# Expert rows in units of 64 instead of blocks of 128, in the mixture-of-experts stage of a vision block

### What does this kernel compute?

```python
logits = t @ gate_w.T + gate_b                      # t: 1024 x 192, gate_w: 8 x 192
top_val, top_idx = jax.lax.top_k(logits, 2)
score = jax.nn.softmax(top_val, axis=-1)
cw = zeros((T, 8)).at[arange(T)[:, None], top_idx].add(score)
for e in range(8):
    he = gelu(t @ w1[e].T + b1[e])                  # w1[e]: 768 x 192
    ye = he @ w2[e].T + b2[e]                       # w2[e]: 192 x 768
    out = out + cw[:, e:e + 1] * ye
return x + out                                      # then a last layer norm
```

### Which lines change?

Expert rows are dealt out in units of 64. A block still has 128 rows, but consists of two units, each with its own expert; the worst case is 39 units, or 20 blocks. Each unit has its own load from DRAM. For the up products the weights of a unit are the stationary operand in pieces of 64 columns, which write partitions 0 to 63 or 64 to 127 of PSUM, and the unit's 64 rows are the moving one: 48 matmul calls per block in place of 12. For the down products each unit's 64 rows are stationary and write their own half of the partitions: 12 calls in place of 6. The first matrix is copied for both units (VectorE for the first, ScalarE for the second), and the second matrix is copied for the second unit (half by each of the two). VectorE adds the bias of the up products and writes to SBUF, and ScalarE does one Gelu over 768 elements per partition. The row in DRAM is 194 words in place of 208, with one score and one target row; GpSimd writes a second copy of the normed row for it. VectorE takes each block's result one block later in its own order than before.

```diff
-RW = D + 2 * E
+RW = D + 2
+UR = 64
 XB = 4
-BLOCKS = (2 * T + E * (P - 1)) // P
+UNITS = (2 * T + E * (UR - 1)) // UR
+BLOCKS = (UNITS + 1) // 2
...
+        w1c = big[:, 0:4 * WU].rearrange("p (b u n) -> p b u n", b=2, u=2)
+        o = 4 * WU
+        hid = big[:, o:o + 2 * HID].rearrange("p (b m q) -> p b m q", b=2, m=MH)
+        w2c = big2[:, 0:2 * MH * D].rearrange("p (b m d) -> p b m d", b=2, m=MH)
...
+        def w2_part(k):
+            return slice(k * MH // 2, (k + 1) * MH // 2)
+
+        def unit_part(u):
+            return slice(u * UR, (u + 1) * UR)
...
             def load_rows(i, b):
-                first = sp.value_load(tab_row[0:1, bass.ds(i, 1)], min_val=0, max_val=E * RS)
-                sp.dma_start(xg[:, b], rows_in[bass.ds(first, P)]).then_inc(s_xg[b], 16)
+                for u in range(2):
+                    first = sp.value_load(tab_row[0:1, bass.ds(2 * i + u, 1)], min_val=0, max_val=E * RS)
+                    sp.dma_start(xg[unit_part(u), b], rows_in[bass.ds(first, UR)]).then_inc(s_xg[b], 16)
...
+                if t >= TG:
+                    pool.wait_ge(*scattered(pair_of(t - TG)))
+                steps.done(nc.gpsimd.tensor_scalar(xd[:, u, 1, 0:D], rs[:, u], mv[:, u, 0:1], rstd[:, u, 0:1],
+                                                   ALU.subtract, ALU.mult))
...
+            def stage_second(i, b):
+                e = act.value_load(tab_e[0:1, bass.ds(2 * i + 1, 1)], min_val=0, max_val=E - 1)
+                nc.scalar.activation(w1c[:, b, 1], w1s[:, bass.ds(e, 1)].rearrange("p o n -> p (o n)"), ACT.Copy
+                                     ).then_inc(s_w1c[1], 1)
+
+            def stage_w2(i, b, downs=None):
+                e = act.value_load(tab_e[0:1, bass.ds(2 * i + 1, 1)], min_val=0, max_val=E - 1)
+                if downs is not None:
+                    act.wait_ge(s_down, downs)
+                nc.scalar.activation(w2c[:, b, w2_part(1)], w2s[:, bass.ds(e, 1), w2_part(1)].rearrange("p o m d -> p (o m) d"),
+                                     ACT.Copy).then_inc(s_w2c[1], 1)
+
             def gelu(i, b):
-                e = act.value_load(tab_e[0:1, bass.ds(i, 1)], min_val=0, max_val=E - 1)
-                act.wait_ge(s_up, i + 1)
-                for m in range(MH):
-                    ins = nc.scalar.activation(hid[:, b, m], up_bank(b, m), ACT.Gelu,
-                                               bias=b1s[:, bass.ds(e, 1), m:m + 1].rearrange("p o n -> p (o n)"))
-                ins.then_inc(s_hid, 1)
+                act.wait_ge(s_sum, i + 1)
+                nc.scalar.activation(hid[:, b], hid[:, b], ACT.Gelu).then_inc(s_hid, 1)
 
             nc.scalar.activation(warm_act[:], minus_half[:, 0:1], ACT.Gelu)
             act.wait_ge(s_tab, 1)
             act.wait_ge(s_wmoe, 16 * N_WMOE)
-            act.wait_ge(s_b1s, 1)
+            stage_second(0, 0)
+            stage_second(1, 1)
+            stage_w2(0, 0)
             turn(0, 0)
             turn(1, 1)
-            with act.Fori(0, (BLOCKS - 3) // 2) as j:
+            for i in range(2):
+                gelu(i, i)
+                stage_second(i + 2, i)
+                turn(i + 2, i)
+                stage_w2(i + 1, 1 - i, i if i > 0 else None)
+            with act.Fori(1, (BLOCKS - 2) // 2) as j:
                 for k in range(2):
                     gelu(2 * j + k, k)
+                    stage_second(2 * j + (k + 2), k)
                     turn(2 * j + (k + 2), k)
-            for i in range((BLOCKS - 3) // 2 * 2, BLOCKS - 1):
+                    stage_w2(2 * j + (k + 1), 1 - k, 2 * j + k)
...
+            def expert(unit):
+                return dve.value_load(tab_e[0:1, bass.ds(unit, 1)], min_val=0, max_val=E - 1)
+
+            def stage_first(b, e):
+                nc.vector.tensor_copy(w1c[:, b, 0], w1s[:, bass.ds(e, 1)].rearrange("p o n -> p (o n)")).then_inc(s_w1c[0], 1)
+
+            def add_bias(i, b, es):
+                dve.wait_ge(s_up, i + 1)
+                for u, e in enumerate(es):
+                    sums = ps[:, 2 + 2 * b:4 + 2 * b, 0:MH // 2 * P].rearrange("p r (m q) -> p m r q", q=P)[:, :, :, unit_part(u)]
+                    to = hid[:, b, :, unit_part(u)].rearrange("p (m r) q -> p m r q", r=2)
+                    bias = b1s[:, bass.ds(e, 1)].rearrange("p o (m r) -> p (o m) r", r=2)
+                    ins = nc.vector.tensor_tensor(to, sums, bias.unsqueeze(3).broadcast_to([P, MH // 2, 2, UR]), ALU.add)
+                ins.then_inc(s_sum, 1)
+
+            def take_y(i, b, xb, es, k, added=None):
+
                 if added is not None:
                     dve.wait_ge(s_add[xb], added)
                 dve.wait_ge(s_down, i + 1)
-                nc.vector.tensor_scalar(tok_g[:, xb], xg[:, xb, bass.ds(e + (D + E), 1)].bitcast(I32),
+                nc.vector.tensor_scalar(tok_g[:, xb], xg[:, xb, D + 1:RW].bitcast(I32),
                                         cst[:, C_TOK + TG + xb:C_TOK + TG + xb + 1], None, ALU.min)
-                nc.vector.tensor_tensor(yb[:, xb], ps[:, 6 + b, 0:D], b2s[:, bass.ds(e, 1)].rearrange("p o n -> p (o n)"),
-                                        ALU.add).then_inc(s_y_biased, 1)
+                for u, e in enumerate(es):
+                    rows = unit_part(u)
+                    ins = nc.vector.tensor_tensor(yb[rows, xb], ps[rows, 6 + b, 0:D],
+                                                  b2s[rows, bass.ds(e, 1)].rearrange("p o n -> p (o n)"), ALU.add)
+                ins.then_inc(s_y_biased, 1)
                 dve.wait_ge(s_y_biased, k)
-                nc.vector.tensor_tensor(yb[:, xb], yb[:, xb], xg[:, xb, bass.ds(e + D, 1)].broadcast_to([P, D]),
-                                        ALU.mult).then_inc(s_y, 1)
-
-            stage_w1(0, 0)
-            stage_w1(1, 1)
-            for i in range(XB):
-                dve.wait_ge(s_up, i + 1)
-                stage_w1(i + 2, i % 2)
-                take_y(i, i % 2, i, i + 1)
+                nc.vector.tensor_scalar(yb[:, xb], yb[:, xb], xg[:, xb, D:D + 1], None, ALU.mult).then_inc(s_y, 1)
+
+            def pair(i):
+                return expert(2 * i), expert(2 * i + 1)
+
+            def stage_w2(b, e):
+                nc.vector.tensor_copy(w2c[:, b, w2_part(0)], w2s[:, bass.ds(e, 1), w2_part(0)].rearrange("p o m d -> p (o m) d")
+                                      ).then_inc(s_w2c[0], 1)
+
+            firsts, seconds = [expert(0), expert(2)], [expert(1)]
+            for b in range(2):
+                stage_first(b, firsts[b])
+            stage_w2(0, seconds[0])
+            dve.wait_ge(s_b1s, 1)
+            for i in range(2 * XB):
+                firsts.append(expert(2 * i + 4))
+                seconds.append(expert(2 * i + 3))
+                add_bias(i, i % 2, (firsts[i], seconds[i]))
+                stage_first(i % 2, firsts[i + 2])
+                if i > 0:
+                    take_y(i - 1, (i - 1) % 2, (i - 1) % XB, (firsts[i - 1], seconds[i - 1]), i,
+                           16 * ((i - 1) // XB) if i > XB else None)
+                stage_w2((i + 1) % 2, seconds[i + 1])
...
+            with dve.Fori(2, BLOCKS // XB - 1) as j:
+                last = pair(XB * j - 1)
+                firsts = [expert(2 * XB * j), expert(2 * XB * j + 2)]
+                seconds = [expert(2 * XB * j + 1)]
                 for b in range(XB):
-                    dve.wait_ge(s_up, XB * j + (b + 1))
-                    stage_w1(XB * j + b + 2, b % 2)
-                    take_y(XB * j + b, b % 2, b, b + 1, 16 * j)
+                    firsts.append(expert(2 * XB * j + (2 * b + 4)))
+                    seconds.append(expert(2 * XB * j + (2 * b + 3)))
+                    add_bias(XB * j + b, b % 2, (firsts[b], seconds[b]))
+                    stage_first(b % 2, firsts[b + 2])
+                    if b == 0:
+                        take_y(XB * j - 1, 1, XB - 1, last, 1, 16 * j - 16)
+                    else:
+                        take_y(XB * j + (b - 1), (b - 1) % 2, b - 1, (firsts[b - 1], seconds[b - 1]), b + 1, 16 * j)
+                    stage_w2((b + 1) % 2, seconds[b + 1])
...
+                for u in range(2):
+                    pe.wait_ge(s_w1c[u], i + 1)
                 pe.wait_ge(s_xgT, i + 1)
+                for u in range(2):
+                    for m in range(MH):
+                        for half in range(2):
+                            at_col = m * P + half * UR
+                            mm(up_bank(b, m)[unit_part(half), unit_part(u)], w1c[:, b, u, at_col:at_col + UR],
+                               xgT[:, b, 0, unit_part(u)], start=(u == 0 and m < 2), stop=False, skip_group_check=True)
+                for u in range(2):
+                    for m in range(MH):
+                        rows = slice(m % 2 * KB, m % 2 * KB + KB)
+                        for half in range(2):
+                            at_col = HID + m // 2 * P + half * UR
```

(135 more changed lines are left out.)

27 lines of the change are left out of this document (8 added, 19 removed).

### What did one profiled run look like?

One profiled execution on the slowest core, in us unless ns is written; L12 is line 12 of the kernel. 1 busy time (PEld: TensorE's weight loads), 2 busy tenths in 40 slices (PEclk: granted clock), 3 DMA queues, 4 the chain that ended last, 5 costly groups with the idle time before them and its releaser, 6 DMA issues.

```text
span 277.4 us, 8148 instructions
## 1 busy us (share of the span) xinstructions
PE 228.2 (82%) x2880; PEld 202.9 (73%) x2881; DVE 143.5 (52%) x496; ACT 142.2 (51%) x414; POOL 85.4 (31%) x93
## 2 busy tenths in 40 slices
PE   6699899789999899686155999999999999999100
PEld 6688679669987688665153989999999999999100
DVE  3136998656889997567840142423342424241154
ACT  1056676534576587334023666666666666664004
POOL 5000072013175451034730033333333324242423
PEclk9599999959999999686566899999999999999755
DMA  6843299900011899200372023231313131322273
GB/s 172 271 135 128 68 282 239 216 3 2 0 62 67 228 324 247 62 4 0 109 254 61 1 33 57 32 59 30 59 30 59 30 59 30 59 32 28 30 227 113
DMA packets 23928, 27.07 MB, mean 98 GB/s; under 512 B 3577, under 2 KB 19963, under 8 KB 23900
## 3 DMA queue, kind: packets, MB, share of 16 engines
q1 hardware_dynamic: 17638, 21.41, 27.9%
q0 software_dynamic: 4080, 3.97, 9.7%
q10 hardware_dynamic: 2182, 1.31, 1.5%
HBM read 19.00 MB, written 7.68 MB: 96 GB/s over the span
## 4 chain that ended last, share of the span: by engine, by line
PE 69%; DVE 10%; DMA 8%; issue 5%; ACT 3%; POOL 3%; SPq 1%; DVEq 0%; ACTq 0%
PE ps L1027 17%; PE ps L1015 11%; PE ps L1019 7%; PE ps L874 6%; PE ps L904 5%; PE ps L965 4%; PE ps L933 3%; PE ps L879 3%; PE ps L919 3%; DMA sb_xin<-patches 3%; POOL rows_in L428 2%; PE ps L952 2%; PE ps L901 2%; PE ps L943 2%; DMA sb_qk<-rows_in 2%
## 5 line engine op out<-in xcount | busy, mean ns | idle before, releaser
L447 POOL DMA_INDIRECT acc<-sb_xin,sb_tok_g x23 | 36.6, 1591 | 82.3 <-DVE sb_xin L797 82.3
L553 ACT ACTIVATE sb_big<-ps,sb_b1s 128x128 f32<-128x128 f32 x138 | 38.2, 376 | 27.0 <-PE ps L1019 27.0
L1027 PE MATMUL ps<-sb_w2s,sb_big 128*128 x276 | 50.8, 334 | 0.0
L1027 PEld LDWEIGHTS ps<-sb_w2s,sb_big 128*128 128x128 f32 x276 | 44.2, 190 | 2.8
L1015 PE MATMUL ps<-sb_qk,sb_big 128*128 128x128 f32 x276 | 36.0, 282 | 0.4 <-ACT sb_qk L545 0.4
L407 POOL TENSOR_TENSOR sb_rstd<-sb_ve,sb_minus_half 128x2 f32<-128x2 f32 (+1 forms) x16 | 10.4, 651 | 83.1 <-DVE sb_ve L659 83.1
L1015 PEld LDWEIGHTS ps<-sb_qk,sb_big 128*128 128x128 f32 x276 | 33.9, 198 | 0.9 <-issue 0.9
L792 DVE TENSOR_SCALAR sb_tok_g<-sb_qk,sb_cst 128x1 int32 x23 | 4.9, 214 | 52.4 <-PE ps L1027 52.4
L784 DVE COPY sb_big<-sb_w1s 128x1152 f32 x23 | 18.1, 788 | 24.7 <-issue 12.4
L615 DVE TENSOR_SCALAR sb_big<-sb_qk,sb_cst 96x256 f32<-96x256 f32 x64 | 19.6, 365 | 8.3 <-ACT sb_qk L485 8.1
L874 PE MATMUL ps<-sb_wtok,sb_xin 128*128 128x192 f32 x96 | 19.8, 363 | 3.6 <-DMA sb_xin<-patches 3.6
(11 more groups left out here) (137 smaller groups left out, 377.7 us busy)
## 6 DMA issues: line engine op xcount, KB each, us to landing
sb_w2s<-w SPq DMA_DIRECT2D x8, 576.0 KB, 7.0
sb_xin<-patches SPq DMA_DIRECT2D x7, 384.0 KB, 5.8
sb_qk<-rows_in SPq DMA_DIRECT2D x23, 104.0 KB, 1.9
sb_w1s<-w SPq DMA_DIRECT2D x8, 288.0 KB, 5.7
sb_w1s<-w SPq DMA_DIRECT2D x24, 96.0 KB, 5.7
acc<-sb_empty SPq DMA_DIRECT2D x1, 1152.0 KB, 8.4
sb_b2s<-b SPq DMA_DIRECT2D x1, 768.0 KB, 6.9
acc<-sb_xr SPq DMA_DIRECT2D x1, 768.0 KB, 4.0
```

Source lines behind the costliest of these rows:

```text
L447: nc.gpsimd.indirect_dma_start(out=acc, out_offset=bass.IndirectOffsetOnAxis(ap=tok_g[:, b], axis=0), in_=yb[:, b], in_offset=None, comput ...
L553: ins = nc.scalar.activation(hid[:, b, m], up_bank(b, m), ACT.Gelu, bias=b1s[:, bass.ds(e, 1), m:m + 1].rearrange("p o n -> p (o n)"))
L1027: ins = mm(ps[:, 6 + b, 0:D], hid[:, b, m], w2s[:, bass.ds(e, 1), m].rearrange("p o n -> p (o n)"), start=(m == 0), stop=(m == MH - 1))
```

### How long did it take before?

| what | value |
|---|---|
| time, median of 3 runs | 276.31 us (276.17 to 279.23) |
| the profiled execution, its own time | 279.28 us |
| its span in the trace | 277.4 us |
| TensorE matmuls busy | 228.2 us (82%), 2880 instructions |
| VectorE busy | 143.5 us (52%) |
| ScalarE busy | 142.2 us (51%) |
| GpSimd busy | 85.4 us (31%) |
| chain that ended last: TensorE's share | 69% |
| TensorE busy, 200 to 240 us | 40.00 of 40.00 us, granted clock 1.00 |
| ScalarE and VectorE busy in the same 40 us | 25.30 and 14.68 us |

### What did the forecast say?

TensorE bounded the expert loop before, 105.1 us for 23 blocks; after the change three engines near 5.2 us, waiting for each other, were to give 5.6 us a block, 112 us, 7 us more: 283 us, range 269 to 296.

### What happened to the run time?

Run time went up by 3.8%.

The changed kernel takes 292.29 us, the median of 4 runs (288.49 to 295.02), against 277.26 us for the kernel before, run beside it. The ratio is 1.038, interval 1.025 to 1.050: slower. The prediction was 283 us (269 to 296), 7 us more than before; measured are 15 us more by the medians and about 10 by the ratio.

The account below looks back on a forecast made before the run.

Parts of the forecast that it names:

- 23 blocks make 105.1 us: Expert loop of the kernel before: TensorE bounds it at 4.57 us a block; three blocks fewer remove 13.7 us.
- Column strips run side by side: Up products on TensorE: pieces in different column strips overlap, about 56 ns per four, so a set costs about 11 ns extra.
- The products over 64 features go from 0.87 to 1.3 us: Up products on TensorE: 48 small instructions take 1.3 us if a 64-column weight load costs twice 14 ns and loads queue.
- the gain is gone: TensorE in the changed kernel: about 5.3 us a block, 106 us for 20, against 105.1 us for 23 before.
- ScalarE needs 5.2 us a block: ScalarE per block: Gelu 0.9, copies 1.3 and 0.7, takeovers of turned rows 1.4, plus two register loads at up to 0.49.
- comes to about 5 as well: VectorE in the changed kernel: its work per block was put at about 5 us, close to the other two engines.
- Three engines near 5.2 that wait for each other should give 5.6.: Expert loop: TensorE, ScalarE and VectorE waiting for each other make 5.6 us a block, 112 us, 7 us more than before.
- The other side: Expert loop: loads and strips hide, register loads overlap; 4.8 us a block, 96 us, kernel 267 us; faster by over 2%: 0.15.

### Why was the prediction right on the direction and wrong on the reasons?

The forecast was 283 us, 7 more than before; the kernel took 292.29 us against 277.26. The main cause of the slowdown is that TensorE is no longer fed in time: VectorE loads expert numbers into registers in bursts of seven at the head of its rolled loop, 5.0 us each time, and SyncE needs two table entries and two row loads per block in a round that has only four row buffers. Taking away VectorE's register loads gave 281.3 us (ratio to the kernel before 1.012), one row load per block in place of two gave a ratio of 1.000, and both together gave 272.1 us, ratio 0.978, against 1.038 for the change as made. That is 17 us for the two, and without them the change would have been a gain. These three kernels use wrong weights or rows for part of the blocks; no kernel that computes everything was run with both causes gone.

- *"23 blocks make 105.1 us" and three fewer save 13.7 us.* The pace of the kernel before was read rightly: 4.57 us a block, TensorE without idle time.
- *Column strips run side by side.* Right. The 48 matmul instructions over 128 features take 1.55 us, inside the 1.4 to 1.7 forecast. The page "TensorE: Matmul & The Clock Gate" of the Trainium skill (section "Part 3: Packing small matmuls — row/col tiling") says that small matmuls placed in different tiles of the array run concurrently. This trace agrees: a pair of 64 columns took 65 ns, where two one behind the other at 0.95 ns a column would take about 120.
- *The products over 64 features go from 0.87 to 1.3 us because weight loads queue.* Wrong: they stay at 0.86 us for 48 instructions, 18 ns each. The estimate doubled the 14 ns of a load of 32 columns, but that figure was an upper bound for a load and a product together, not the time of a load.
- *TensorE needs about 5.3 us a block, so "the gain is gone".* This is the step that failed. TensorE needs 4.88 us, 98 us for 20 blocks: 1.55 and 0.86 for the up products and 2.47 for down and the transposes, a little over the 2.3 to 2.4 forecast, so the miss is the 0.4 us of the products over 64 features. Of the 13.7 us, 20 times 0.31 or 6.2 us are given back on TensorE, and 7.5 us are left; the run with both causes removed shows 6 us of them. With the kernel before and only its up products cut into strips (and TensorE's register load moved ahead of the transposes) a block took 4.77 us in place of 4.57.
- *ScalarE needs 5.2 us a block.* Wrong as a limit: its six instructions take about 4.0 us, it was busy 31 of 40 us in the run without both causes, where TensorE never waited, although its register loads were still there. (The forecast's terms make 5.3, not 5.2, and its rows show only 0.91 of the 1.4 us for the turned rows; the trace has 0.46 for the rest.)
- *VectorE "comes to about 5 as well", a register load at up to 0.49.* Nearly right as a sum: the instructions are 3.5 us and a load is 0.72 us, 4.9 with two. But an average hides where they stand. Two loads inside a block cost nothing (unrolled, with two loads a block, ratio 1.015; without any, 1.012). Seven in a row stop VectorE for 5.0 us, which four row buffers don't bridge, and the interval between blocks grew to 7.4 and 8.2 us. The second of these was followed by a block of 7.5 us at the lower clock (granted 0.50).
- *"Three engines near 5.2 that wait for each other should give 5.6."* The number came near by luck. Away from the loop heads the interval is 5.3 us, set not by a busy engine but by a round: 5.0 us on TensorE, then 5.7 us for result, SyncE, DMA and transposes, for two blocks. Before, the second part took 4.1 us and fitted into a block of 4.57; with two table reads and two loads by SyncE it no longer fits into 4.88. The prediction left SyncE and the row loads out. With the loop heads and the lower clock the average from 166.98 to 261.21 us was 5.9 us a block, so that 5.6 lay between two figures whose causes it did not name.
- *The other side, 4.8 us a block and 267 us.* It was nearly the right picture of what TensorE allows (4.88); the run with both causes removed came to 272.1 us.

### What carries over to other kernels?

When work is cut into smaller units, count what is done once per unit by the engines that feed the busy one: table reads, register loads, DMA issues, and follow the round that frees a buffer and fills it again, with its latencies, against the buffers there are. Look at the head of each rolled loop: register values that were carried in the unrolled part are loaded again there, one behind the other. Put a register load where enough work of its engine stands ahead of it, and check that in the trace after every change in instruction lengths.

### What did the runs show of the hardware that was not expected?

- A load of an expert number into a VectorE register takes 0.72 us from one to the next (200.84 to 201.55 us), of which 0.31 is the read and 0.19 address work.
- A register load of TensorE was hidden or not by how long the work ahead of it took. In the kernel before, its up products being 24 matmul instructions, the table was read 1.5 us before the down products began. With the up products cut into 96 shorter ones it was read 0.3 us before the last of them ended, the down products began 0.8 us after the read, and TensorE stood idle for 0.42 to 0.56 us in most blocks. By an estimate from the two traces about 17 matmul instructions were still to run at the read in both: 5 of 119 ns and 12 of 73 ns in the one, 1.5 us, and 17 of 18 ns in the other, 0.3 us. Moved behind the down products, in the place ahead of the transposes, the read came 1.5 us before these and the idle time was gone.
- That only some instructions wait ahead of the load looks like a limited queue. The page "TensorE: Matmul & The Clock Gate" of the Trainium skill (section "Architectural detail: the array is 16× 32×32, not 1× 128×128") gives TensorE a queue of 64 entries. The traces do not confirm the 64: about 17 matmuls with as many weight loads are 34, and the 24 up products of the kernel before with theirs are 48, which would fit, yet the table was read 0.8 us after they had begun. No run here varied the count to find the depth.
- Four tiles of 64 by 64 in float32 work at 18 ns per instruction, two strips of 128 by 64 at 32 ns.
- Behind an idle time of 2.98 us at 237.02 us the granted clock was 0.50 for about 6 us, with TensorE busy for 5.7 of the 6 us before that idle time; behind 2.42 us of idle time at 213.24 us it stayed at 1.00. No run here was made to find what decides it.
- Most row loads landed 2.0 to 2.4 us after their issue. At the 11th block it was 3.0 us in the changed kernel, 3.7 without VectorE's register loads and 3.3 with its loop unrolled, and each time TensorE stood idle for 1.6 to 2.1 us. The cause is not known.
